# One-hot build of a segment-sum pass moved from VectorE to GpSimd and ScalarE

**Profile.** One profiled execution on the slowest core, in us unless ns is written; L12 is line 12 of the kernel. 1 busy time (PEld: TensorE's weight loads), 2 busy tenths in 40 slices (PEclk: granted clock), 3 DMA queues, 4 the chain that ended last, 5 costly groups with the idle time before them and its releaser, 6 DMA issues.

```text
span 5193.4 us, 70078 instructions
## 1 busy us (share of the span) xinstructions
PE 3357.9 (65%) x18583; PEld 2280.0 (44%) x18623; DVE 2899.6 (56%) x6801; ACT 1120.5 (22%) x2397; POOL 1783.6 (34%) x1964
## 2 busy tenths in 40 slices
PE   0030555567986666656777777775552999559985
PEld 0020333333444444445666666664331555435553
DVE  8998999940006666655666666665557000440026
ACT  0001555510000000023444444443221000200013
POOL 3777777776000000006777777770000000000000
PEclk9999755589998999876777777776665999779998
DMA  4332677799973333202222222232000666046620
GB/s 109 98 109 73 229 249 251 244 248 245 201 162 93 93 93 93 73 32 67 75 74 74 74 74 74 75 72 20 11 7 25 215 199 192 0 150 202 199 84 22
DMA packets 674619, 607.50 MB, mean 117 GB/s; under 512 B 347482, under 2 KB 611839, under 8 KB 668040
## 3 DMA queue, kind: packets, MB, share of 16 engines
q1 hardware_dynamic: 284804, 303.11, 20.2%
q10 hardware_dynamic: 317828, 158.22, 11.6%
q0 software_dynamic: 71936, 145.53, 10.4%
HBM read 370.25 MB, written 159.44 MB: 102 GB/s over the span
## 4 chain that ended last, share of the span: by engine, by line
PE 43%; DVE 30%; issue 14%; DVEq 6%; DMA 4%; ACT 2%; POOL 0%; ACTq 0%; SPq 0%; POOLq 0%
PE ps L1710 15%; PE ps L1853 7%; PE ps L1744 6%; PE ps L1787 5%; DVE arena L851 3%; DVE big L851 3%; DMA att<-atab 3%; DVE arena L1070 3%; DVEq L863 3%; PE ps L1617 2%; PE ps L1609 2%; DVE arena L773 2%; PE ps L1832 2%; PE ps L1602 1%; DVE att L1011 1%
## 5 line engine op out<-in xcount | busy, mean ns | idle before, releaser
L552 POOL DMA_INDIRECT arena<-ky_table,idx x590 | 575.3, 975 | 1283.6 <-issue 1239.4
L605 POOL DMA_INDIRECT payload<-arena,sidx x830 | 809.6, 975 | 259.2 <-issue 188.1
L1787 PE MATMUL ps<-arena 128*128 128x129 f32 x1760 | 420.0, 341 | 211.1 <-DVE att L1011 197.9
L1710 PE MATMUL ps<-arena 128*128 128x385 bf16 (+1 forms) x2450 | 422.6, 328 | 56.4 <-DVE st L1269 32.4
L1744 PE MATMUL ps<-att,arena 128*128 128x512 bf16 (+1 forms) x1872 | 405.8, 375 | 65.0 <-DMA att<-atab 61.5
L1787 PEld LDWEIGHTS ps<-arena 128*128 128x128 f32 x1760 | 296.7, 211 | 338.3 <-DVE att L1011 253.3
L1710 PE MATMUL ps<-arena,big 128*128 128x385 bf16 (+1 forms) x2352 | 402.7, 326 | 0.0
L1011 DVE TENSOR_TENSOR att<-att,ps 128x129 f32 x880 | 254.4, 289 | 247.3 <-issue 78.8
L1112 DVE TENSOR_TENSOR big<-big,ps 128x193 f32 x792 | 282.1, 356 | 192.1 <-PE ps L1853 98.2
L1602 PE MATMUL ps<-cst,arena 128*128 128x128 f32 (+1 forms) x588 | 131.9, 385 | 367.4 <-DVE arena L773 118.7
L1853 PE MATMUL ps<-arena 128*128 128x193 f32 x1180 | 365.6, 460 | 1.8 <-DVE big L1112 1.6
(11 more groups left out here) (309 smaller groups left out, 5091.4 us busy)
## 6 DMA issues: line engine op xcount, KB each, us to landing
arena<-atab SPq DMA_DIRECT2D x98, 800.0 KB
atab<-att ACTq DMA_DIRECT2D x49, 1568.0 KB, 5.9
big<-atab SPq DMA_DIRECT2D x98, 768.0 KB
arena<-payload SPq DMA_DIRECT2D x88, 655.0 KB
arena<-in_edge_attr SPq DMA_DIRECT2D x83, 640.0 KB
payload<-arena,sidx POOLq DMA_INDIRECT x831, 5.1
arena<-ky_table,idx POOLq DMA_INDIRECT x590, 2.6
ky_table<-arena SPq DMA_DIRECT2D x7, 672.0 KB, 3.5
```

Source lines behind the costliest of these rows:

```text
L552: pool.indirect_dma_start(out=to, out_offset=None, in_=table, in_offset=bass.IndirectOffsetOnAxis(ap=idx[:, k:k + 1], axis=0)).then_inc(s_ ...
L605: pool.indirect_dma_start(out=payload, out_offset=bass.IndirectOffsetOnAxis(ap=sidx[:, h * BT + k:h * BT + k + 1], axis=0), in_=ring[:, h ...
L1710: ins = m.matmul(ps[:, i * 512:i * 512 + w], pieces[i][q][:, h, :], hspw[:, k, 0:w], start=k == 0, stop=k == NB - 1)
L1787: m.matmul(ps[:, bank:bank + SW], onehot[:, slot, :], ring[:, slot, D:D + SW], start=True, stop=True).then_inc(S["s_ps"], 1)
```

**Starting point.**

| | before |
|---|---|
| time, median of 3 runs | 5184.8 us (5183.2 to 5186.65) |
| the profiled execution's own time | 5195.33 us |
| its span in the trace | 5193.4 us |
| the payload pass, first product to last sum | 1550.5 to 2192.5 us |
| in 1552 to 2192 us: PE busy, DVE busy, ACT and POOL busy | 440.45, 389.37, 0 us |
| granted TensorE clock in four quarters of that stretch | 0.91, 0.94, 0.91, 0.89 |

**Task.**

```python
src = edge_index[0]
sums = jax.ops.segment_sum(edge_attr, src, num_segments=n)
cnt = jax.ops.segment_sum(jnp.ones((edge_attr.shape[0],), edge_attr.dtype), src, num_segments=n)
v_e = sums / jnp.maximum(cnt, 1.0)[:, None]
```

**Modification.** The one-hot is built in two engines. GpSimd waits until the lot's products are done and its new rows have landed, then writes iota minus key (ten chunks at once) into the one-hot tile. ScalarE copies the keys aside, takes the absolute value in place, and then relu(1 - x) in place, which is 1 where the difference was 0 and 0 elsewhere. VectorE keeps only the sums; its registers for the block numbers of two batches are loaded with one load per turn. The table of block numbers is zeroed first, since the wider load also reads its gaps.

```diff
+            pool.wait_ge(S["added"], 1)
+            with pool.Fori(0, TURNS) as turn:
+                for h in range(2):
+                    lot = slice(h * BT, (h + 1) * BT)
+                    free(pool, 0, turn * 2 + h)
+                    pool.wait_ge(s_pay[h], turn * 16 + 16 + 16 * (SCAT_TURNS + 1))
+                    pool.tensor_tensor(onehot[:, lot, :], over(c_("iota", 0, P), BT),
+                                       along(ring[:, lot, 2 * D + 1], P), ALU.subtract).then_inc(s_diff[h], 1)
...
+                chain(v.memset(blk_s[:, :], 0))
...
+            pair = regs + [dve.alloc_register(f"dve_pair{k}") for k in range(BSTRIDE)]
...
-            def p_hot(bt, h, use):
-
-                dve.wait_ge(s_pay[h], use * 16 + 16 + 16 * (SCAT_TURNS + 1))
-                lot = slice(h * BT, (h + 1) * BT)
-                chain(v.tensor_copy(meta_s[:, bass.ds(bt * BT, BT), :], ring[:, lot, 2 * D + 1:ROW]))
-                v.tensor_tensor(onehot[:, lot, :], over(iota_ps[:, 0:P], BT),
-                                along(meta_s[:, bass.ds(bt * BT, BT), 0], P), ALU.is_equal).then_inc(s_oh[h], 1)
...
-            p_hot(0, 0, 0)
-            with dve.Fori(0, TURNS - 1) as turn:
-                chain.loop(turn, 2)
+            with dve.Fori(0, TURNS) as turn:
+                dve.load(pair, blk_s[0:1, bass.ds(turn * 2 * BSTRIDE, BSTRIDE + BT)])
                 for h in range(2):
-                    bt = turn * 2 + h
-                    bs = blocks(blk_s, bt)
-                    p_sums(bt, h, bs, range(0, BT // 2))
-                    p_hot(bt + 1, 1 - h, turn + h)
-                    p_sums(bt, h, bs, range(BT // 2, BT))
-            chain.end(TURNS - 1)
-            p_hot(BATCHES - 1, 1, TURNS - 1)
-            for h in range(2):
-                bt = BATCHES - 2 + h
-                p_sums(bt, h, blocks(blk_s, bt), range(0, BT))
+                    bs = [dve.snap(r, min_val=0, max_val=NB - 1) for r in pair[h * BSTRIDE:h * BSTRIDE + BT]]
+                    p_sums(turn * 2 + h, h, bs, range(0, BT))
...
             act.wait_ge(S["added"], 1)
+            with act.Fori(0, TURNS) as turn:
+                chain.loop(turn, 2)
+                for h in range(2):
+                    bt, lot = turn * 2 + h, slice(h * BT, (h + 1) * BT)
+                    act.wait_ge(s_pay[h], turn * 16 + 16 + 16 * (SCAT_TURNS + 1))
+                    copy(meta_s[:, bass.ds(bt * BT, BT), :], ring[:, lot, 2 * D + 1:ROW])
+                    act.wait_ge(s_diff[h], turn + 1)
+                    chain(a.activation(onehot[:, lot, :], onehot[:, lot, :], ACT.Abs))
+                    a.activation(onehot[:, lot, :], onehot[:, lot, :], ACT.Relu, scale=-1.0,
+                                 bias=c_("ones", 0, 1)).then_inc(s_oh[h], 1)
+            chain.end(TURNS)
```

More of the change, by code:

```diff
@@ L360, in gnn_kernel @@
         s_oh = [sem(f"s_oh{i}") for i in range(2)]
+        s_diff = [sem(f"s_diff{i}") for i in range(2)]
         s_row = [sem(f"s_row{i}") for i in range(ADEEP * BT)]
```

**Effect.** Run time stayed within half a per cent, up by 0.47%.

The changed kernel takes 5209.9 us (median of 5 runs, 5204.35 to 5211.59) against 5184.8 us (5 runs, 5182.97 to 5187.22): 1.0047 times as long, 95% interval 1.0035 to 1.0058, so 25 us slower. The profiled execution took 5204.35 us, its span is 5202.5 us.

A forecast was written before the change was run, and what follows sets the result against it. The prediction took the series loop of a lot, with only two lots, to bound the payload pass: 15.0 us plus 1 us for lower clock, 16.0 us a turn, about 62 us more over 44 turns; 5245 us, range 5180 to 5325.

The forecast's parts named there:

- That VectorE set the turn before: Payload pass before the change: VectorE's sums, copies, compares and loads in series set a two-batch turn of about 14.6 us.
- That VectorE's relief gains nothing, since the loop of a lot takes its place: Payload pass: VectorE would need some 11 us a turn, but the lengthened loop with just two lots takes 16.0 us.
- The sum, 15 us for the loop and 1 us for the clock, 16.0 us a turn, 62 us in all: Payload pass: loop terms of 15.0 us plus 1 us for lower clock, 1.4 us more a turn, times 44.
- ten products, clock included: TensorE in a lot's loop: ten products at 0.43 us make 4.3 us, plus 1 us a turn for lower clock.
- load of a lot: Reload of a lot in its loop, from issue to the reader's start: 4.8 us.
- GpSimd's subtraction: GpSimd's step in a lot's loop: estimated at 2.8 us, about twice VectorE's 1.49 us for this shape.
- ScalarE's two passes: ScalarE in a lot's loop: at least 1.24 us each, about 2.6 us with the wait between them.
- hand-overs: Semaphores between the steps of a lot's loop: 0.5 us a turn.
- The clock: TensorE in the pass: idle about 3 us per batch, then products at 0.64 us apiece, adding 1 us a turn.
- The way to the faster side: Payload pass: GpSimd subtracts as fast as VectorE, clock holds, loop closes in about 13.6 us; kernel about 5140 us; faster 0.15.

**Why the change was slower, and by less than forecast.**

**Main cause.** Building the one-hot in two further engines put their work in series into the loop of a ring with only two lots: a lot's ten products, its reload (about 4.4 us), GpSimd's subtraction (2.35 us), ScalarE's two passes (2.65 us), and then its products again, which start at half clock after a gap of about 6 us. The chain of waits of the changed kernel holds these steps and no VectorE work. A turn of two batches takes 15.27 us on average in this loop where VectorE, with everything on it, took 14.57 us: 30.8 us over 44 turns, which is the measured slowing of 25 us to within what the other stages differ from one execution to the next. Taking one 1.27 us ScalarE step out of the loop lowered the turn by 1.68 us and the kernel to 0.990 of the time before, and keeping TensorE at full clock through the gap lowered the turn by 1.77 us and the kernel also to 0.990. So the loss comes of the two together, the steps in series and the low clock behind the gap: with that one step less, or with the full clock, the turn is shorter than before (13.59 and 13.50 us).

**That VectorE set the turn before: right.** Before, TensorE's idle time ahead of the products was ended by VectorE's sums (197.9 of 211.1 us). With just the block numbers loaded for two batches at once, and VectorE otherwise as before, the turn fell by 0.24 us; the lengths of VectorE's loads (1.82 us in place of twice 1.07 us) give 0.31 us.

**That VectorE's relief gains nothing, since the loop of a lot takes its place: right.** VectorE's busy time fell from 98 to 62 us in 160 us of the pass, and it spent the rest mostly waiting for products.

**The sum, 15 us for the loop and 1 us for the clock, 16.0 us a turn, 62 us in all: this step failed, by the sizes of its terms.** The pass grew by 30.8 us, half of the forecast. The terms:

| term of a turn | forecast, us | measured, us |
|---|---|---|
| ten products, clock included | 4.3 + 1.0 | about 4.95 and 6.0 in turn, mean 5.5 |
| load of a lot | 4.8 | 4.4 |
| GpSimd's subtraction | 2.8 | 2.35 |
| ScalarE's two passes | 2.6 | 2.65 |
| hand-overs | 0.5 | 0.5 |
| sum | 16.0 | 15.4 |

Two terms were too large: the subtraction by 0.45 us and the load by 0.4 us. The products, clock included, came out some 0.2 us longer than forecast. Together that is about 0.6 us a turn, or 26 us of the 31 us by which the pass was over-forecast; the rest is mostly that the pass isn't made of 44 whole loops (from loop to loop it is 15.43 us, the pass divided by 44 is 15.27 us). The subtraction had no like row and was taken as about twice VectorE's 1.49 us; it is 1.58 times that. The load was read off a single batch at the end of the pass, up to the moment at which VectorE could start. The Trainium skill, GPSIMD Engine Reference, section "Elementwise — side-by-side cycle accounting", gives 4497 ns for an addition of two inputs over 2048 float32 elements; scaled to 1280 elements that is 2.81 us, an estimate from that page, close to the forecast's 2.8 us. The trace's 2352 ns decides: this subtraction, whose two inputs are both broadcast, is faster than that.

**The clock: right as a term, wrong in its make-up.** The forecast had TensorE idle for about 3 us ahead of each batch; it is idle for about 6 us once a turn, ahead of the first lot only, and the second lot's products follow at full clock. The forecast also put 1 us of slow clock on top of ten products at 0.43 us. That spacing was VectorE's pace, not TensorE's (five sums took 2.01 us there, one every 0.43 us, and in the changed kernel, where a second lot's products run ahead, ten take 4.19 us, the same pace): with the clock kept up by fillers the ten products take 3.50 us, and the slow start costs about 2 us a turn (5.5 less 3.5). The two errors nearly cancel, so it is luck that this term came out close. The Trainium skill, TensorE: Matmul & The Clock Gate, section "Part 1: The HAM clock gate", says that the clock has only two levels, 1.2 and 2.4 GHz. The trace agrees for the first lot's products: they start 0.64 us apart or 0.33 us apart, with little in between.

**The way to the faster side.** It was put as a subtraction as fast as VectorE's together with a clock that holds, closing the loop in 13.6 us (its own terms, 15.0 less 1.3, give 13.7). The clock alone is enough: with 40 filler products behind each turn's second lot the turn fell to 13.50 us with the subtraction at 2.35 us.

**What stays open.** Those fillers were not tried in the kernel before; there VectorE set the turn and the granted clock was already 0.89 to 0.94, so little is to be expected, but no run shows it. No run has a ring of three lots, so that the loss would go with a third lot is argued and not shown. The difference between the pass's 30.8 us and the kernel's 25 us is not traced to a cause.

**What to carry to other kernels.**

Work moved from a busy engine to idle ones is free only if it doesn't lengthen the loop by which a buffer comes round again. Add up, for one buffer, everything from its release to its next release, and compare that with the time that the busiest engine needs for as many batches as there are buffers: here 15.4 us in the changed kernel against VectorE's 14.6 us for two batches in the kernel before. Once that loop sets the pace, each step in it costs its whole duration: the 1.27 us step taken out gave that back, and with the clock 1.68 us in all. And when the matrix engine's waits merge into one long gap, price the products behind it at the lower clock, or fill the gap.

**What the runs showed of the hardware.**

- GpSimd subtracts two broadcast float32 inputs into 128x1280 in 2.35 us; VectorE's compare of the same shape took 1.49 us. VectorE's sums stayed at 290 ns (293 ns at most), those few that ran beside the subtraction included, so no contention is seen.
- ScalarE's absolute value of 128x1280 float32 within SBUF took 1.27 us, and the pass with a bias column 1.36 us.
- VectorE's load of register values took 1.07 us for 10 and 1.82 us for 22: an estimate from these two is 0.06 us a register above some 0.4 us.
- Gaps of about 6 us do not cost the same every time: after 6.49 us four products ran at the lower clock, after 5.86 us eight, and turns of about 14.8 and 15.9 us alternate.
